# Attention stage: rows normalized by ScalarE, the order of each engine's turn changed, and the score mask accumulated by TensorE

## The edit

The mask becomes a bf16 tile that TensorE multiplies by a diagonal of 32768 and leaves in PSUM; the score products accumulate onto it, with the scale moved into the queries. VectorE takes the maxima, and ScalarE the exponentials, straight from PSUM; the masked copies in SBUF are gone. The two normalized rows are made by ScalarE as scale times row plus shift, where GpSimd makes the shift by one more multiplication, from the mean that VectorE negates. Every engine's turn is reordered: ScalarE normalizes first, VectorE begins with the maxima and adds the values' bias last, GpSimd divides before it takes the power, and TensorE projects queries and keys before the output and values. The values and the experts' scores move to other PSUM banks, and the scatters count on one semaphore for each side.

```diff
-        "adj_off": sb("adj_off", [P, P]),
+        "adj_off": sb("adj_off", [P, P], BF16),
...
-            v.tensor_scalar(c["adj_off"][:], c["adj_f"][:], 0.0, OFF, ALU.is_equal, ALU.mult)
+            v.tensor_scalar(c["adj_off"][:], c["adj_f"][:], 0.0, OFF / BIG, ALU.is_equal, ALU.mult)
...
@@ -1992,11 +1998,14 @@
                     def score(s):
 
                         pe.wait_ge(qk_sb.sem, qk_sb.at(s, 1))
-                        pe.wait_ge(v_sb.sem, v_sb.at(s, 1))
+                        for r in range(4):
+                            mm(ps[:, r, 0:2 * P].rearrange("p (h k) -> p h k", h=2), c["big_ident"][:], c["adj_off"][:].unsqueeze(1).to_broadcast([P, 2, P]),
+                               start=True, stop=True, skip_group_check=True)
                         for h in range(H):
                             part = slice(D1 * (h % 4), D1 * (h % 4) + D1)
                             at = P * (h // 4)
-                            last = mm(ps[:, h % 4, at:at + P], qkT[part, 0, h // 4], qkT[part, 1, h // 4], start=True, stop=True)
+                            last = mm(ps[:, h % 4, at:at + P], qkT[part, 0, h // 4], qkT[part, 1, h // 4], start=False, stop=True,
+                                      skip_group_check=True)
                         last.then_inc(s_ps.sem, 1)
 
                     def turn_probs(s, side):
@@ -2026,12 +2035,12 @@
 
                     def select(s):
                         for k in range(2):
-                            last = mm(ps[:, 3, D:D + E1], bothT[:, 0, k], wsel[:, k], start=k == 0, stop=k == 1)
+                            last = mm(ps[:, HEADS + 1, 0:E1], bothT[:, 0, k], wsel[:, k], start=k == 0, stop=k == 1)
                         last.then_inc(sel_ps.sem, 1)
 
                     def project_values(s):
                         for k in range(2):
-                            last = mm(ps[:, 1, D:2 * D], bothT[:, 1, k], wqkv[:, 2, k], start=k == 0, stop=k == 1)
+                            last = mm(ps[:, HEADS, 0:D], bothT[:, 1, k], wqkv[:, 2, k], start=k == 0, stop=k == 1)
                         last.then_inc(v_ps.sem, 1)
 
                     def project_out(s):
@@ -2061,6 +2070,8 @@
                     def turn(s, parity):
                         if has(s, 1):
                             score(s + 1)
+
+                            pe.wait_ge(v_sb.sem, v_sb.at(s + 1, 1))
                         if has(s, 0):
                             turn_probs(s, parity)
                         if has(s, -1) or has(s, 2):
@@ -2072,17 +2083,14 @@
                             weigh(s, parity)
                         if has(s, -1) or has(s, 2):
                             pe.wait_ge(both_sb.sem, both_sb.at(s + 2, 1))
-                        if has(s, 1):
-
-                            pe.wait_ge(masked.sem, masked.at(s + 1, 1))
                         if has(s, -1):
                             select(s - 1)
                         if has(s, 2):
-                            project_values(s + 2)
+                            project(s + 2)
                         if has(s, 0):
                             project_out(s)
                         if has(s, 2):
-                            project(s + 2)
+                            project_values(s + 2)
                         if has(s, -1):
                             ranks(s - 1)
 
@@ -2091,15 +2099,33 @@
                 @block.scalar
                 def _(act):
                     a = nc.scalar
-                    act.wait_ge(w_in, 16 * 9)
+                    act.wait_ge(bias_ready, 1)
 
                     def exponentials(s, side, heads):
                         for h in heads:
-                            last = a.activation(probs[:, side, h], probs[:, side, h], ACT.Exp, bias=neg_max[:, h:h + 1],
+                            at = 2 * (h % 4) + h // 4
+                            last = a.activation(probs[:, side, h], ps[:, h % 4, P * (h // 4):P * (h // 4) + P], ACT.Exp, bias=neg_max[:, at:at + 1],
                                                 accum_out=psum[:, h:h + 1])
                         return last
 
+                    def normalize(s, parity):
+                        act.wait_ge(rstd_ready.sem, rstd_ready.at(s + 3, 2))
+                        if has(s, 0) and has(s, -2):
+
+                            act.wait_ge(scattered[parity], scattered_of(s - 2, parity))
+                        both = []
+                        if has(s, 3):
+                            both.append((1, x[:, 1 - parity], xn[:]))
+                        if has(s, 0):
+                            both.append((0, acc[:, bass.ds(s, 1)].rearrange("p a d -> p (a d)"), x3n[:, parity]))
+                        hold(act)
+                        for n, src, dst in both:
+                            last = a.activation(dst, src, ACT.Identity, bias=shift[:, n:n + 1], scale=rstd[:, n:n + 1])
+                        last.then_inc(normed.sem, 1)
+
                     def turn(s, parity):
+                        if has(s, -1) or has(s, 2):
+                            normalize(s - 1, 1 - parity)
                         if has(s, 0):
                             for half in range(2):
                                 act.wait_ge(probsT_ps.sem, probsT_ps.at(s, half + 1))
@@ -2117,7 +2143,7 @@
                             a.activation(aoT[:], ps[:, OUT, 0:D], ACT.Copy).then_inc(aoT_sb.sem, 1)
                         if has(s, -1):
                             act.wait_ge(sel_ps.sem, sel_ps.at(s - 1, 1))
-                            a.activation(sig_e[:], ps[:, 3, D:D + E1], ACT.Exp, scale=-1.0).then_inc(sig_ready.sem, 1)
+                            a.activation(sig_e[:], ps[:, HEADS + 1, 0:E1], ACT.Exp, scale=-1.0).then_inc(sig_ready.sem, 1)
                         if has(s, 1):
                             exponentials(s + 1, 1 - parity, range(2, H)).then_inc(exp_ready.sem, 1)
                         if has(s, 2):
@@ -2125,7 +2151,8 @@
                             for n in range(2):
                                 for m in range(2):
                                     at = 2 * P * n + P * m
-                                    last = a.activation(qkT[:, n, m], ps[:, BOTH, at:at + P], ACT.Identity, bias=bqk[:, n, m:m + 1])
+                                    last = a.activation(qkT[:, n, m], ps[:, BOTH, at:at + P], ACT.Identity, bias=bqk[:, n, m:m + 1],
+                                                        scale=(SCALE, 1.0)[n])
                             last.then_inc(qk_sb.sem, 1)
 
                     run(act, turn)
@@ -2149,8 +2176,14 @@
                         g.tensor_tensor(acc[:, bass.ds(s, 1)].rearrange("p a d -> p (a d)"), x[:, side], bo[:], ALU.add).then_inc(residual_ready.sem, 1)
 
                     def deviations(s, part):
+                        if not isinstance(s, int) or s > -3:
+
+                            pool.wait_ge(normed.sem, normed.at(s + 2, 1))
                         pool.wait_ge(var_ready.sem, var_ready.at(s + 3, 1))
                         g.tensor_tensor(rstd[:, part], var[:, part], c["minus_half"][:, part], ALU.pow).then_inc(rstd_ready.sem, 1)
+                        pool.wait_ge(rstd_ready.sem, rstd_ready.at(s + 3, 1))
+                        pool.wait_ge(mean_ready.sem, mean_ready.at(s + 3, 1))
+                        g.tensor_tensor(shift[:, part], mv[:, part, 0], rstd[:, part], ALU.mult).then_inc(rstd_ready.sem, 1)
 
                     def divide(s, side):
                         pool.wait_ge(prec_ready.sem, prec_ready.at(s, 1))
@@ -2164,15 +2197,16 @@
                             scatter(s - 2, parity)
                         if has(s, 3):
                             residual(s + 3, 1 - parity)
+                        if has(s, 1):
+                            divide(s + 1, 1 - parity)
                         if has(s, 0) or has(s, 3):
                             deviations(s, slice(0 if has(s, 0) else 1, 2 if has(s, 3) else 1))
-                        if has(s, 1):
-                            divide(s + 1, 1 - parity)
 
                     pool.wait_ge(cleared, 16)
                     pool.wait_ge(w_in, 16 * 9)
                     run(pool, turn)
-                    pool.wait_ge(scattered.sem, scattered.at(NB, 0))
+                    for side in range(2):
+                        pool.wait_ge(scattered[side], 16 * NB)
 
                 @block.vector
                 def _(dve):
@@ -2191,18 +2225,14 @@
                         v.tensor_copy(row_now[:, side], row_f[:]).then_inc(settled.sem, 1)
                         steps.close()
 
-                    def mask_scores(s, side):
+                    def largest_scores(s):
                         dve.wait_ge(s_ps.sem, s_ps.at(s, 1))
-                        for r in range(4):
-                            last = v.scalar_tensor_tensor(probs[:, side, r:H:4], ps[:, r, 0:2 * P].rearrange("p (h k) -> p h k", h=2),
```

(67 more changed lines are left out.)

## What the kernel has to compute

```python
x = x + _L1_gnn_ref(_layernorm(x, axis=-1), adj, ...)     # 8 heads of 32
x = x + _L1_ffn_ref(_layernorm(x, axis=-1), ...)

def _layernorm(x, axis):
    m = jnp.mean(x, axis=axis, keepdims=True)
    v = jnp.var(x, axis=axis, keepdims=True)
    return (x - m) / jnp.sqrt(v + eps)

def _L1_gnn_ref(h, adj, Wq, bq, Wk, bk, Wv, bv, Wo, bo):
    q = split_heads(h @ Wq.T + bq)      # k and v likewise
    scores = jnp.einsum('bhqd,bhkd->bhqk', q, k) * (1.0 / np.sqrt(32))
    scores = jnp.where((adj == 0)[None, None], -jnp.inf, scores)
    out = jnp.einsum('bhqk,bhkd->bhqd', jax.nn.softmax(scores, axis=-1), v)
    return out.transpose(0, 2, 1, 3).reshape(b, n, 256) @ Wo.T + bo

# the experts' choice: sel = sigmoid(xt @ expert_sel.T); lax.top_k(sel, 2)
```

## Where the time went without the edit

| | |
|---|---|
| time, median of 3 | 4909.96 us (4905.57 to 4925.21) |
| profiled execution: time, span | 4915.96 us, 4913.8 us |
| busy over the span | TensorE 74%, VectorE 58%, ScalarE 33%, GpSimd 36% |
| attention stage, 4000 to 4200 us: granted TensorE clock | 0.92 |
| the same: ScalarE busy | 107.34 of 200 us |
| L2048, query and key projection, 4000 to 4300 us | 48.9 us in 25 turns |
| L2034, value projection, one instruction | 421 ns |
| L2117, ScalarE copy of 256 columns out of PSUM | 361 ns |
| L2058, bf16 matmul of 32 columns | 176 ns |

### Profiler output for the unedited kernel

The page is one execution under the profiler, slowest core; times in us unless marked ns, Lnnn a source line. Parts: engine busy times, 40 slices in busy tenths (PEclk is TensorE's granted clock), DMA queues, the critical chain, the costliest instruction groups (busy, mean ns, idle before and its releaser), DMA issues. The chain is left out here.

```text
span 4913.8 us, 186274 instructions
## 1 busy us (share of the span) xinstructions
PE 3657.1 (74%) x74096; PEld 2658.1 (54%) x74097; DVE 2848.8 (58%) x8705; ACT 1640.1 (33%) x4452; POOL 1764.8 (36%) x2082
## 2 busy tenths in 40 slices
PE   6888888888888844777787777787865666766940
PEld 4655565556555632555555555555544555555840
DVE  5556655665566537565656555564335777775633
ACT  3433443344334421222222222222214555553210
POOL 2322332233223327443434344343113444442036
PEclk8888998899889975999889898989888999997975
DMA  2333333333333342545454545445442111112654
GB/s 76 113 123 112 100 113 123 112 100 113 123 112 100 112 144 75 146 139 149 136 158 128 157 130 158 128 141 149 137 108 58 45 43 43 43 44 70 189 161 146
DMA packets 686608, 559.84 MB, mean 114 GB/s; under 512 B 231680, under 2 KB 587136, under 8 KB 686464
## 3 DMA queue, kind: packets, MB, share of 16 engines
q1 hardware_dynamic: 674176, 524.76, 35.7%
q0 software_dynamic: 12288, 33.57, 2.1%
HBM read 295.47 MB, written 262.67 MB: 114 GB/s over the span
## 5 line engine op out<-in xcount | busy, mean ns | idle before, releaser
L534 PE MATMUL a_ps<-a_wqkvg,a_x1nT 128*128 128x512 f32 x1024 | 544.2, 693 | 0.0
L1476 ACT ACTIVATE c_uu<-c_ps 128x128 f32<-128x128 f32 x512 | 141.4, 276 | 936.4 <-PE c_ps L1259 936.4
L694 POOL TENSOR_TENSOR a_rnorm<-a_ss,minus_half 128x16 f32<-128x16 f32 x64 | 185.6, 2900 | 647.1 <-DVE a_ss L859 647.1
L1557 POOL TENSOR_TENSOR c_decay<-c_far,c_to_end 128x384 f32<-128x384 f32 (+2 forms) x192 | 150.2, 808 | 618.9 <-DVE c_q_mix L1660 543.3
L534 PEld LDWEIGHTS a_ps<-a_wqkvg,a_x1nT 128*128 128x128 f32 x1024 | 225.1, 226 | 269.3 <-issue 269.3
L1242 PE MATMUL c_ps<-c_uu,c_k_mix 32*32 32x64 f32 x12288 | 267.0, 239 | 62.8 <-ACT c_uu L1476 46.4
L635 ACT ACTIVATE a_tanh<-a_ps 128x512 f32<-128x512 f32 x256 | 152.2, 595 | 315.4 <-PE a_ps L534 315.4
L687 POOL TENSOR_TENSOR a_rstd<-a_var,minus_half 128x2 f32<-128x2 f32 x64 | 44.7, 698 | 589.8 <-DVE a_var L744 589.8
L1242 PEld LDWEIGHTS c_ps<-c_uu,c_k_mix 32*32 32x32 f32 x12288 | 175.8, 113 | 137.5 <-issue 137.4
L577 PE MATMUL a_ps<-a_pT,a_qk 128*128 128x256 f32 x1024 | 237.5, 385 | 0.0
L2098 ACT ACTIVATE d_probs<-d_probs,d_neg_max 128x128 f32<-128x128 f32 x512 | 198.5, 392 | 107.0 <-DVE d_neg_max L2201 107.0
(11 more groups left out here) (356 smaller groups left out, 9475.4 us busy)
## 6 DMA issues: line engine op xcount, KB each, us to landing
scratch_kqT<-a_kqT SPq DMA_DIRECT2D x128, 512.0 KB
c_kqT<-scratch_kqT SPq DMA_DIRECT2D x128, 512.0 KB, 4.1
scratch_vs<-a_vs SPq DMA_DIRECT2D x64, 512.0 KB
c_vs<-scratch_vs SPq DMA_DIRECT2D x128, 256.0 KB, 4.1
c_far<-scratch_reach SPq DMA_DIRECT2D x256, 96.0 KB, 2.7
e_tile_x<-scratch_sorted_x SPq DMA_DIRECT2D x160, 128.0 KB, 2.1
scratch_sorted_y<-e_tile_y SPq DMA_DIRECT2D x40, 512.0 KB, 3.0
scratch_gate<-a_gate SPq DMA_DIRECT2D x64, 256.0 KB
```

Source lines behind the costliest of these rows:

```text
L534: last = mm(ps[:, u, bank], x1nT[:, u, k], wqkvg[:, n, k], start=k == 0, stop=k == 1)
L694: chain.done(g.tensor_tensor(rnorm[:, u], ss[:, u], c["minus_half"][:, 0:2 * H], ALU.pow))
L1557: last = g.tensor_tensor(decay[:, :, :, at:at + n], far[:].rearrange("p t (g s) -> p t g s", g=HG)[:, :, :, at:at + n], near[:, :, :, k:k ...
```

## A guess before measuring

VectorE was taken to bound the 12.0 us attention turn; afterwards the output loop's terms sum to 9.5 us, with 0.8 us allowance about 10.4 us, saving about 100 us over 64 turns: 4,817 us, within 4,770 to 4,880.

## Timing with the edit

Change in run time: -3.2%.

The changed kernel takes 4757.69 us (median of 4, 4751.4 to 4759.9) against 4907.76 us before: recorded ratio 0.9677, 95% interval 0.9648 to 0.9706 (the quotient of the two medians, 0.9694, lies inside it), some 150 us less. Forecast were 4817 us and a range of 4770 to 4880 us.

What follows compares the result with a forecast made beforehand.

Steps and rivals of the forecast that it cites:

- VectorE bounds the turn before: Attention stage before the change: VectorE, busy 9.2 us of a 12.0 us turn, sets the turn; each block's scores wait for it.
- It falls to about 5.9 us and no longer bounds: VectorE's load per attention turn after losing the masked copies (1.40 us), both normalizations (2.08 us) and a wait.
- The ring through the residual addition, power, normalization and output projection binds next and sums to 9.5 us: Loop through one block's output: 1.83 us to the power, power 0.72, shift 0.5, normalizations 0.8, TensorE's part 5.6.
- Some 0.8 us for handovers and collisions, so 10.3 to 10.5 us: Allowance put on top of the output loop's 9.5 us; a turn at 10.4 us saves 1.6 us.
- The sum's two large terms, 1.83 us and 5.28 us: Residual addition to the power's start, 1.83 us; TensorE from turning the rows to the output projection's end, 5.28 us before adjustments.
- The little taken off besides for ScalarE's queue: Small deduction from the saving of about 100 us, for turns that meet in ScalarE's longer queue.
- TensorE busy some 8.9 us a turn: TensorE's load per attention turn after gaining four bf16 products of 256 columns, estimated at 0.45 us together.
- The 8.4 us it started from: TensorE's busy time per attention turn before the change, from 139.50 us busy in 200 us.
- The way to the other side: a ring of queues over 12.3 us: ScalarE, GpSimd and a third queue wait for each other over 12.3 us; kernel about 4,935 us; slower 0.05.

## Review

### Why the prediction was wrong in size

The main cause of the gain, 4907.76 to 4757.69 us, is neither move of work by itself but the new orders of the engines' turns, together with a TensorE clock that no longer falls. With both moves (the mask to TensorE, the normalization to ScalarE) and the old orders the kernel took 4910.88 us, as long as before. A turn at TensorE's full clock (granted 1.00) had become shorter there, 11.18 us against 11.9 to 12.1 us, but more than half of the turns ran at a clock of 0.62 to 0.86 and took 12.2 to 13.5 us, which used it up. With that kernel's TensorE waits filled by useless products, which kept the clock at 1.00, it took 4857.33 us; with the new orders, under which the clock stays at 1.00 without filling, 4757.69 us. So of about 153 us, some 54 us are what the moves give once the clock no longer falls, and 100 us the shorter rings through the engines' queues, a turn of 9.57 us against 11.18 us at the same clock. (A ring is a chain of waits over several engines that leads from a step of one block to the same step of the next; its length is the least a turn can take.) In the old orders VectorE added the values' bias early in its turn and stood 3.5 us for TensorE's value projection; that ring is what the new orders open. TensorE's order alone, put back, cost 26 us; how the rest divides between VectorE's and GpSimd's orders no run tells.

The split follows this path; in another sequence of steps the shares could differ, and no run has the new orders without either move. The moves are needed all the same: with the new orders, the mask put back on VectorE cost 128 us and the normalization put back cost 182 us, of which filling TensorE's wait took off 98 us.

Point by point:

- *VectorE bounds the turn before.* Right in the main. It was busy 9.3 us of 12.0, and turns took 11.9 to 12.1 us with TensorE's clock at 1.00 and at 0.86 alike. It also stood 0.9 us a turn for GpSimd's power and 0.6 us for the value projection, so its turn was part of a ring.
- *It falls to about 5.9 us and no longer bounds.* Right: 6.2 to 6.3 us in a turn of 9.6. But with the old orders its relief shortened only the turns at the full clock, by 0.8 us, and the kernel's time not at all.
- *The ring through the residual addition, power, normalization and output projection binds next and sums to 9.5 us.* The sum came out at the measured turn, 9.57 us, partly by luck: its terms were off and cancelled. From addition to power it was 2.17 us for 1.83, the two normalizations took 1.15 us with the handover for 0.8, the shift with its handovers 0.45 us for 0.5, and TensorE's part 4.99 us for 5.6. That this ring is the longest one was not shown.
- *Some 0.8 us for handovers and collisions, so 10.3 to 10.5 us.* This is the step that failed. The sum's two large terms, 1.83 us and 5.28 us, had been read from the start of one operation to the start or end of another, handovers included, and the ring measured 9.48 us plus 0.19 us to the next addition: the mean turn was 9.57 us, and 0.8 us in 64 turns are 51 us of the 59 us missed. The little taken off besides for ScalarE's queue, some 10 us, was not there either.
- *TensorE busy some 8.9 us a turn.* Too much: 7.8 to 7.9 us, with the mask's four products in it (0.60 us). The 8.4 us it started from mixed turns at a clock of 1.00 and of 0.86, in which TensorE was busy 7.8 and 9.0 us. The forecast took the clock as fixed. TensorE's part of the ring had been read from a turn whose clock was 0.50 from 4106.0 to 4108.1 us; the weighting took 1.08 us there and 0.64 us after the change, at a clock of 1.00. With the normalization back on VectorE the projection of queries and keys took 3.76 us at half clock for 2.03, and the one turn after the change at 0.73 took 12.74 us.
- *The way to the other side: a ring of queues over 12.3 us.* It did not come about: the turn was 9.57 us. A mean turn above 12.3 us was seen only with the normalization back on VectorE, 12.74 us, where the full-clock turn was 10.65 us: the ring alone would not have done it, but ring and clock together made the kernel slower than before. With the old orders the mean turn was 12.12 us.

On the clock, the Trainium skill, page "TensorE: Matmul & The Clock Gate", section "A second HAM failure mode: psum-queue depth-cycling", tells of one kernel in which short idles between groups of matmuls made the clock swing between its half and full levels (the page's 1.2 and 2.4 GHz). The traces agree: clocks between 1.00 and 0.62 over a turn where TensorE waits up to 1.6 us at several places in it, and 1.00 once products fill the waits. With that in mind a forecast would have asked for each variant whether TensorE's waits shrink. Here filling them took off 54 us with the old orders and 98 us with the normalization on VectorE.

What stays open: with the changed kernel, the ring through the output and those through the experts' choice and ScalarE's exponentials close within 0.3 us of each other (in its timeline the reciprocals begin at 4102.53 us, the output projection ends near 4102.6, the addition begins at 4102.78). No run tells which one is the longest.

### What to carry to other kernels

When the bound engine is relieved, add up the next ring through the in-order queues from start-to-start times at one clock, look for every ring that a shared bank or buffer closes, and put no allowance on top of a sum that holds its handovers. An engine's load says little here: the same useful work in another order was worth 100 us at the same clock. Look in particular for an operation early in one engine's turn that needs a result from late in another's. If the new ring holds TensorE, its granted clock becomes part of the time; read turn lengths by clock, and if short waits pull it down, close them, or fill them with products that nobody reads to see what the clock is worth.

### What the runs showed of the hardware

- Useless TensorE work made a kernel faster: four products of 128 columns in f32 a turn, 1.06 us, took 98 us off (4939.65 to 4841.98 us), as the granted clock in the stage rose from 0.81 to 1.00.
- With the normalization on VectorE the clock fell to 0.81 in the stage, though none of TensorE's waits for another engine from 3800 to 4300 us was longer than 1.6 us. One projection took 3.76 us at a granted clock of 0.50 and 2.03 us at 1.00.
- VectorE took a maximum over 1024 columns in 1216 ns from PSUM and 1220 ns from SBUF. ScalarE took 0.60 us to normalize 256 columns from SBUF with a scale and a bias for each row, where its copy of 256 columns from PSUM took 0.36 us before the change and 0.40 us after.
